# A Mamba block between two 4-bit feed-forward layers: f_n written tile by tile between the gates, and the block scaling of x moved from the front of an iteration to its end

## The chip, the core and the metric

The kernel runs on one core of a Trainium2 chip. Such a core has a matrix engine (TensorE, PE in the profile), a vector engine (VectorE, DVE), an activation engine (ScalarE, ACT), a general one (GpSimd, POOL) and a queue for transfers (SyncE, SP). Each runs its own list of instructions in order, and they wait for one another by semaphores. The metric is the device time of one execution in microseconds.

## The reference

The input is x of 16 sequences x 256 tokens x 128 features, float32. Three layers follow each other, each on a layer norm of its input:

```python
x = x + 0.5 * ffn(layernorm(x))      # 4-bit feed-forward, 128 -> 352 -> 128
x = x + mamba(layernorm(x))          # selective state space, 256 channels, 16 states
x = x + 0.5 * ffn(layernorm(x))

def fp4_quant_dequant(x):            # blocks of 16 along the last axis
    scale = max(max|xb| / 6, 1e-12)
    idx = searchsorted(_MID, |xb / scale|)
    return _GRID[idx] * sign(xb) * scale      # _GRID = 0 .5 1 1.5 2 3 4 6

def ffn(x):
    gate, y = q(x) @ q(w_gate).T, q(x) @ q(w_up).T
    h = silu(gate) * y
    return q(h) @ q(w_down).T                 # q = fp4_quant_dequant

# mamba, per channel d and state n, over the tokens t:
h[t] = exp(dt[t] * A) * h[t-1] + dt[t] * x[t] * B[t];  y[t] = sum_n h[t] * C[t]
```

## The kernel before

**Pipeline.** The sequences go through a software pipeline whose iterations are numbered i = -5 to 19. In iterations 0 to 15 the state space layer of sequence i runs. The feed-forward layers run in four stages, one iteration apart: `start` (statistics for the layer norm), `head` (x is normalized into f_n, quantized and transposed), `body` (gate and up products, h = silu(gate) * up, quantization of h), `end` (down product and residual sum). Each stage works on tiles of 128 tokens: a sequence has two for the first layer and two for the second, and as a second layer runs some iterations behind a first one, a stage has four tiles in the middle of the run and two at its start and end. Heads have four tiles in iterations 2 to 11, bodies in 3 to 12.

**State space part.** The 16 states are worked through in eight chunks of two. For chunk c VectorE makes `dBx` for the chunk ahead (`dBx_chunk`, both states in one product of 1,024 columns) and scans both states (`scan_state(k, c, j)`, j = 0, 1, 512 columns each). The decays of a scan come from ScalarE (`dA`), for eleven of the 16 states through two PSUM buffers (`dA_ps`) and for five, (1,1), (2,0), (2,1), (3,0) and (4,0), through SBUF (`dA_sb`, made ahead). A `dA` for a PSUM buffer waits for the scan that read it before. GpSimd multiplies a finished chunk by C (`hC_chunk`), and TensorE sums it in PSUM (`sum_states`).

**Quantization of x.** It is a chain across engines, one instruction on each. ScalarE writes f_n (`normalize`). VectorE takes the block maxima (`block_max`, x_am) and makes scales and their inverses (`scales`, x_inv and x_sc). GpSimd multiplies f_n by x_inv (`by_block`, into x_xn). ScalarE makes the magnitude x_m in bfloat16 (`magnitude`). VectorE rounds with two additions (`add_big`, `take_big`, into x_q). GpSimd multiplies by x_sc (`by_block`, x_xn again). TensorE transposes into u_ps, ScalarE copies to xqT, and TensorE multiplies by the weights (`gate_up`). h goes through a chain of the same kind (h_am, h_inv, h_xn, h_m, h_q, h_xn), with 704 columns for two tiles and 1,408 for four.

**Order.** It is written by hand: each engine has a function `iteration(k)` whose calls stand in the order in which they run, and between chunks of the state space part stand the pieces of the other stages. On GpSimd position c of the loop handles chunk c - 1. SyncE brings B and C of a chunk pair to all partitions by a transfer (`bring_BC`).

## Time and profile before

| | |
|---|---|
| median of 3 runs | 809.58 us (808.76 to 810.99) |
| the profiled execution | 809.93 us, its span 807.9 us |
| VectorE busy | 718.8 us, 89% of the span |
| TensorE busy | 577.5 us, 71% |
| GpSimd busy | 563.5 us, 70% |
| ScalarE busy | 525.3 us, 65% |
| TensorE's granted clock | 0.852 of full speed, mean |
| DMA | 73.5 MB, mean 91 GB/s |

The span runs from the first instruction to the last; the time of the execution is a little longer. Busy times count the engine's instructions from start to end. An instruction that has been issued and stands for something other than a semaphore counts as busy. The first scan starts at 84.02 us and the last ends at 756.38 us. The 16 iterations between them last from 35 to 45 us. "L670" is line 670 of the kernel before. VectorE's spans overlap a little, as the end of one lies behind the start of the next: what an instruction costs in a row of others is the distance from its start to the next start.

### The profile page before, as it was taken

How to read it: one execution, taken by the hardware profiler on the slowest of the kernel's cores; microseconds unless marked ns; L12 is line 12 of the kernel's file. 1: busy time of each engine (PE TensorE's matmuls, PEld its weight loads, DVE VectorE, ACT ScalarE, POOL GpSimd, SP SyncE). 2: the span in 40 equal slices, each digit the busy share in tenths (PEclk: the TensorE clock that was granted, in tenths of full speed). 3: DMA queues.
4: the chain of work that ended last, by engine and by line, in shares of the span. 5: the costliest groups of instructions: out<-in, count | busy, mean ns of one | idle time of the engine just before them, and what ended most of it. 6: DMA issues, size and time to landing. Idle time of an engine off the chain costs nothing. (4 is left out here: it accounts for less than half of the span.)

```text
span 807.9 us, 9307 instructions
## 1 busy us (share of the span) xinstructions
PE 577.5 (71%) x2903; PEld 441.9 (55%) x2903; DVE 718.8 (89%) x1025; ACT 525.3 (65%) x1158; POOL 563.5 (70%) x380
## 2 busy tenths in 40 slices
PE   2657778787776768587787677785887858666555
PEld 1344556565554647465565556574756647555443
DVE  6342989999999999999999999999999998999742
ACT  3454867677776676867767766768677666764442
POOL 3341769686868777777868687777787786877532
PEclk9868888889898979899898979798989889887675
DMA  3004241524141413332332414233333224430000
GB/s 82 0 7 142 77 163 55 162 75 143 60 157 52 161 63 107 116 107 105 92 94 76 148 53 150 74 107 110 107 104 114 65 80 131 151 101 18 7 13 13
DMA packets 30093, 73.54 MB, mean 91 GB/s; under 512 B 3324, under 2 KB 13661, under 8 KB 30045
## 3 DMA queue, kind: packets, MB, share of 16 engines
q1 hardware_dynamic: 29056, 72.53, 28.0%
q8 instruction: 23, 0.38, 0.2%
q10 hardware_dynamic: 988, 0.43, 0.2%
q14 instruction: 26, 0.20, 0.1%
HBM read 70.33 MB, written 2.62 MB: 90 GB/s over the span
## 5 line engine op out<-in xcount | busy, mean ns | idle before, releaser
L358 POOL TENSOR_TENSOR hC<-hs,BC 128x1024 f32<-128x1024 f32 x128 | 359.8, 2811 | 30.5 <-DVE hs L670 29.2
L670 DVE TENSOR_TENSOR_SCAN hs<-dA_ps,dBx 128x512 f32<-128x512 f32 x176 | 211.2, 1207 | 5.8 <-ACT dA_ps L440 5.6
L440 ACT ACTIVATE dA_ps<-dt,negA 128x255 f32<-128x255 f32 x352 | 151.9, 467 | 56.7 <-DVE hs L670 56.4
L833 PE MATMUL y_ps<-ident,hC 128*128 128x128 f32 x1024 | 144.6, 288 | 17.0 <-POOL hC L358 16.7
L650 DVE TENSOR_TENSOR dBx<-BC,dtx_ps 128x1024 f32<-128x1024 f32 x128 | 152.7, 1193 | 0.0
L833 PEld LDWEIGHTS y_ps<-ident,hC 128*128 128x128 f32 x1024 | 125.8, 150 | 31.7 <-POOL hC L358 22.4
L670 DVE TENSOR_TENSOR_SCAN hs<-dA_sb,dBx 128x512 f32<-128x512 f32 x80 | 110.0, 1407 | 0.0
L847 PE MATMUL f_ps<-wguT,xqT 128*128 128x352 f32 x64 | 35.7, 649 | 63.0 <-ACT xc L497 63.0
L350 POOL TENSOR_TENSOR x_xn<-x_q,x_sc 128x256 f32<-128x256 f32 (+1 forms) x22 | 18.1, 821 | 84.3 <-DVE x_q L591 82.5
L854 PE MATMUL f_ps<-ident,h_xn 128*128 128x128 f32 (+1 forms) x128 | 24.4, 301 | 65.6 <-ACT hqT L475 51.4
L875 PE MATMUL a_ps<-nT,inT 128*128 128x256 f32 x256 | 70.5, 437 | 0.0
L440 ACT ACTIVATE dA_sb<-dt,negA 128x255 f32<-128x255 f32 x160 | 68.5, 496 | 0.0
L875 PEld LDWEIGHTS a_ps<-nT,inT 128*128 128x128 f32 x256 | 59.3, 232 | 11.9
L946 PE MATMUL f_ps<-wdT,hqT 128*128 128x128 f32 (+1 forms) x384 | 60.2, 323 | 2.7 <-ACT hqT L475 2.7
L339 POOL TENSOR_TENSOR f_rstd<-f_mv,eps 128x2 f32<-128x2 f32 (+1 forms) x22 | 22.2, 1010 | 55.3 <-DVE f_mv L631 55.3
L946 PEld LDWEIGHTS f_ps<-wdT,hqT 128*128 128x128 f32 (+1 forms) x384 | 56.7, 234 | 5.3 <-ACT hqT L475 5.0
L854 PEld LDWEIGHTS f_ps<-ident,h_xn 128*128 128x128 f32 (+1 forms) x128 | 14.6, 141 | 74.7 <-ACT hqT L475 56.2
L847 PEld LDWEIGHTS f_ps<-wguT,xqT 128*128 128x128 f32 x64 | 15.2, 268 | 72.6 <-ACT zs L493 65.3
L350 POOL TENSOR_TENSOR h_xn<-h_q,h_sc 128x704 f32<-128x704 f32 (+1 forms) x22 | 42.6, 1937 | 8.0 <-DVE h_q L591 8.0
L717 DVE TENSOR_TENSOR h<-sg,up 128x704 f32<-128x704 f32 (+1 forms) x22 | 26.4, 1202 | 22.7 <-ACT up L468 22.7
L350 POOL TENSOR_TENSOR h_xn<-h,h_inv 128x704 f32<-128x704 f32 (+1 forms) x22 | 42.6, 1935 | 4.8 <-DVE h_inv L581 4.8
L543 ACT COPY dt<-a_ps 128x512 f32<-128x512 f32 x16 | 9.4, 586 | 55.8 <-PE a_ps L958 55.8
(144 smaller groups left out, 1193.8 us busy)
## 6 DMA issues: line engine op xcount, KB each, us to landing
BC<-bc_rows SPq DMA_DIRECT2D x64, 1024.0 KB, 6.1
fx<-in_L_attn_x_dram SPq DMA_DIRECT2D x16, 128.0 KB, 2.1
out_dram<-yo SPq DMA_DIRECT2D x16, 128.0 KB, 1.9
bc_rows<-bc SPq DMA_DIRECT2D x16, 32.0 KB, 1.5
in_raw<-in_L_attn_in_proj_w_dram ACTq DMA_DIRECT2D x1, 256.0 KB
sg<-in_L_ffn_w_down_dram SPq DMA_DIRECT2D x1, 176.0 KB, 3.2
sg<-in_L_ffn_w_gate_dram SPq DMA_DIRECT2D x2, 64.0 KB, 3.4
op_raw<-n_L_attn_out_proj_w_dram ACTq DMA_DIRECT2D x1, 128.0 KB
```

The lines of the kernel that those rows point to most:

```text
L339: nc.gpsimd.tensor_tensor(rs[:, a:b], mv[:, a:b, 1], eps[:, a:b], ALU.add).then_inc(S[name + "_var"], 1)
L350: nc.gpsimd.tensor_tensor(blocks(dst), blocks(src), per_block(scale, nb), ALU.mult).then_inc(S[done], 1)
L358: nc.gpsimd.tensor_tensor(hC[b][:], hs[b][:], C.unsqueeze(2).to_broadcast([P, CN, NH, L]), ALU.mult).then_inc(S["hC_ok"], 1)
L440: last = nc.scalar.activation(dst[:, hh, 1:L], dt[p][:, hh, 1:L], ACT.Exp, scale=negA[:, hh, s:s + 1])
L650: nc.vector.tensor_tensor(dBx[c % 2][:], BC[g][:, 0, at:at + CN, :].unsqueeze(2).to_broadcast([P, CN, NH, L]), dtx_ps[:].unsqueeze(1).to_b ...
L670: nc.vector.tensor_tensor_scan(hs[s][:, j].rearrange(flat), dA.rearrange(flat), dBx[c % 2][:, j].rearrange(flat), 0.0, ALU.mult, ALU.add). ...
L717: nc.vector.tensor_tensor(h[:, ba:bb], sg[:, ba:bb], up[:, ba:bb], ALU.mult).then_inc(S["h_ready"], 1)
L833: last = nc.tensor.matmul(y_ps[:, t, hh * P:(hh + 1) * P], hC[c % RING][:, j, hh, t * P:(t + 1) * P], ident[:], is_transpose=True, start=F ...
L847: nc.tensor.matmul(g[:, 0:FI], lhsT, wguT[:, 0, :], start=True, stop=True)
L854: last = nc.tensor.transpose(hidden_banks[q][0:rows, t * P:(t + 1) * P], h_xn[:, t, r:r + rows], ident[:])
L875: last = nc.tensor.matmul(a_ps[:, hh, :], inT[:, hh * TAPS + q, :], nT[:, q:q + L], start=(q == 0), stop=(q == TAPS - 1))
L946: last = nc.tensor.matmul(f_ps[:, t, :], hqT[0:rows, q, t * P:(t + 1) * P], wdT[0:rows, q, :], start=(q == 0), stop=(q == NF - 1))
```

## The change

Of the quantization of x, only the place in the iteration changes; each instruction is the same and there are as many. On VectorE the maxima go from behind chunk 0 to behind the maxima of h after chunk 4, the scales from chunk 1 to ahead of the scales of h, and the two roundings from chunk 5 to behind the residual sums in chunk 6. On GpSimd the first product of x goes from position 1 to position 6, and the second from position 6 to position 7. ScalarE makes the magnitude of x in chunk 6 and writes f_n two tiles at a time between the gates, with one semaphore count a tile, rather than all of it at the start. TensorE transposes x after it has summed chunk 5.

```diff
@@ GpSimd, iteration(k) @@
                 for c in range(NC):
+                    if c == 7 and k.head:
+                        a, b = k.head
+                        by_block(x_xn[:, a:b], x_q[:, a:b], x_sc[:, a:b], (b - a) * XB, "x_round", feeds(i - 1), "x_quant")
                     if c == 7 and k.norm:
                         layer_norm(p_mv, p_rstd, p_shift, 0, TS, "p", norms(i))
                     if c == 6 and k.head:
                         a, b = k.head
-                        by_block(x_xn[:, a:b], x_q[:, a:b], x_sc[:, a:b], (b - a) * XB, "x_round", feeds(i - 1), "x_quant")
+                        wait_past(pool, "x_trans", feeds(i - 2))
+                        by_block(x_xn[:, a:b], f_n[:, a:b], x_inv[:, a:b], (b - a) * XB, "x_inv", feeds(i - 1), "x_norm")
                     if k.has_chunk(c - 1):
                         hC_chunk(k, c - 1)
...
-                    if c == 1 and k.head:
-                        a, b = k.head
-                        wait_past(pool, "x_trans", feeds(i - 2))
-                        by_block(x_xn[:, a:b], f_n[:, a:b], x_inv[:, a:b], (b - a) * XB, "x_inv", feeds(i - 1), "x_norm")
@@ ScalarE @@
+            def normalize_tile(dst, src, scale, shift, t):
+                return nc.scalar.activation(dst[:, t, :], src[:, t, :], ACT.Identity, scale=scale[:, t:t + 1],
+                                            bias=shift[:, t:t + 1])
...
+            def f_tiles(k, a, b):
+
+                for t in range(a, b):
+                    normalize_tile(f_n, fx[(k.n - 1) % RING], f_rstd, f_shift, t).then_inc(S["f_norm"], 1)
...
                 if k.head:
                     ha, hb = k.head
-                    normalize(f_n, fx[(n - 1) % RING], f_rstd, f_shift, ha, hb, "f", feeds(i - 1))
+                    act.wait_ge(S["f_shift"], feeds(i - 1))
...
                 if k.body:
-                    for t in range(a, b):
+                    gate_up(k, a)
+                f_tiles(k, ha, min(ha + 2, hb))
+                if k.body:
+                    gate_up(k, a + 1)
+                f_tiles(k, min(ha + 2, hb), hb)
+                if k.body:
+                    for t in range(a + 2, b):
                         gate_up(k, t)
...
                 dA(k, 5, 0)
-                if k.head:
-                    magnitude(x_m[:, ha:hb], x_xn[:, ha:hb], "x", feeds(i - 1))
...
                 dA(k, 6, 0)
+                if k.head:
+                    magnitude(x_m[:, ha:hb], x_xn[:, ha:hb], "x", feeds(i - 1))
                 dA(k, 6, 1)
@@ VectorE, iteration(k) @@
                 scan_state(k, 0, 1)
-                if k.head:
-                    block_max(x_am[:, a:b], f_n[:, a:b], "f_norm", "x_amax", F)
 
                 scan_state(k, 1, 0)
                 dBx_chunk(k, 2)
-                if k.head:
-                    scales(x_am[:, a:b], x_sc[:, a:b], x_inv[:, a:b], "x", F)
                 scan_state(k, 1, 1)
...
                     block_max(h_am[:, ba:bb], h[:, ba:bb], "h_ready", "h_amax", BF)
+                if k.head:
+                    dve.wait_ge(S["f_norm"], tiles_before(i))
+                    nc.vector.tensor_reduce(x_am[:, a:b].rearrange("p t b -> p (t b)"), blocks(f_n[:, a:b]), AX.X, ALU.max,
+                                            apply_absolute_value=True).then_inc(S["x_amax"], 1)
 
                 scan_state(k, 5, 0)
                 dBx_chunk(k, 6)
-                if k.head:
-                    add_big(x_xn[:, a:b], x_m[:, a:b], x_q[:, a:b], "x", F)
...
+                scan_state(k, 5, 1)
                 if k.head:
-                    take_big(x_m[:, a:b], x_q[:, a:b], "x", F)
-                scan_state(k, 5, 1)
+                    scales(x_am[:, a:b], x_sc[:, a:b], x_inv[:, a:b], "x", F)
...
                     last.then_inc(S["f_res"], 1)
+                if k.head:
+                    add_big(x_xn[:, a:b], x_m[:, a:b], x_q[:, a:b], "x", F)
+                    take_big(x_m[:, a:b], x_q[:, a:b], "x", F)
                 scan_state(k, 6, 1)
@@ TensorE, iteration(k) @@
                 sum_states(k, 4)
+
+
+                sum_states(k, 5)
                 if k.head:
                     ha, hb = k.head
                     pe.wait_ge(S["x_quant"], feeds(i - 1))
...
                     last.then_inc(S["x_trans"], 1)
-
-
-                sum_states(k, 5)
```

The instructions of VectorE around chunks 0 to 2 of an iteration with four tiles, before: from the last scan of chunk 0 to the product dBx for chunk 3.

```order
L670 SCALAR_TENSOR_TENSOR hs<-dA_ps,dBx 128x512
L636 TENSOR_REDUCE x_am<-f_n 128x32
L670 SCALAR_TENSOR_TENSOR hs<-dA_ps,dBx 128x512
L650 TENSOR_TENSOR dBx<-BC,dtx_ps 128x1024
L578 TENSOR_SCALAR x_inv<-x_am 128x32
L579 TENSOR_SCALAR x_sc<-x_am 128x32
L581 RECIPROCAL x_inv<-x_inv 128x32
L670 SCALAR_TENSOR_TENSOR hs<-dA_sb_1,dBx 128x512
L670 SCALAR_TENSOR_TENSOR hs<-dA_sb_0,dBx 128x512
L650 TENSOR_TENSOR dBx<-BC,dtx_ps 128x1024
```

The same place now:

```order
L686 SCALAR_TENSOR_TENSOR hs<-dA_ps,dBx 128x512 x2
L666 TENSOR_TENSOR dBx<-BC,dtx_ps 128x1024
L686 SCALAR_TENSOR_TENSOR hs<-dA_sb_1,dBx 128x512
L686 SCALAR_TENSOR_TENSOR hs<-dA_sb_0,dBx 128x512
L666 TENSOR_TENSOR dBx<-BC,dtx_ps 128x1024
```

The maxima and the three scale instructions are gone, and the first scan that reads dA_sb stands directly behind dBx.

VectorE around chunk 6 before, from the scales of h to the last scan of the chunk:

```order
L578 TENSOR_SCALAR h_inv<-h_am 128x88
L579 TENSOR_SCALAR h_sc<-h_am 128x88
L581 RECIPROCAL h_inv<-h_inv 128x88
L670 SCALAR_TENSOR_TENSOR hs<-dA_ps,dBx 128x512
L650 TENSOR_TENSOR dBx<-BC,dtx_ps 128x1024
L741 TENSOR_TENSOR fx<-g_ps,x_2 128x256
L749 SCALAR_TENSOR_TENSOR yo<-f_ps,fx 128x256
L752 SCALAR_TENSOR_TENSOR x_1<-f_ps,fx 128x256
L670 SCALAR_TENSOR_TENSOR hs<-dA_ps,dBx 128x512
```

And now, from the scale of h to the same scan:

```order
L595 TENSOR_SCALAR h_sc<-h_am 128x88
L597 RECIPROCAL h_inv<-h_inv 128x88
L686 SCALAR_TENSOR_TENSOR hs<-dA_ps,dBx 128x512
L666 TENSOR_TENSOR dBx<-BC,dtx_ps 128x1024
L755 TENSOR_TENSOR fx<-g_ps,x_2 128x256
L763 SCALAR_TENSOR_TENSOR yo<-f_ps,fx 128x256
L766 SCALAR_TENSOR_TENSOR x_1<-f_ps,fx 128x256
L603 SCALAR_TENSOR_TENSOR x_q<-x_m,x_xn 128x512
L607 SCALAR_TENSOR_TENSOR x_q<-x_m,x_q 128x512
L686 SCALAR_TENSOR_TENSOR hs<-dA_ps,dBx 128x512
```

The two roundings of x stand between the residual sums and the last scan of chunk 6.

GpSimd over the back half of an iteration before, from hC of chunks 1 to 4 to the layer norm of the state space input:

```order
L358 TENSOR_TENSOR hC<-hs,BC 128x1024 x4
L350 TENSOR_TENSOR x_xn<-x_q,x_sc 128x512
L358 TENSOR_TENSOR hC<-hs,BC 128x1024
L350 TENSOR_TENSOR h_xn<-h,h_inv 128x1408
L339 TENSOR_TENSOR p_rstd<-p_mv,eps 128x2
```

The same place now, with hC of chunks 0 to 4 in its first row:

```order
L358 TENSOR_TENSOR hC<-hs,BC 128x1024 x5
L350 TENSOR_TENSOR x_xn<-f_n,x_inv 128x512
L358 TENSOR_TENSOR hC<-hs,BC 128x1024
L350 TENSOR_TENSOR h_xn<-h,h_inv 128x1408
L350 TENSOR_TENSOR x_xn<-x_q,x_sc 128x512
L339 TENSOR_TENSOR p_rstd<-p_mv,eps 128x2
```

The first product of x stands ahead of hC of chunk 5, and the second behind the product of h by its inverse scales.

## Rows read from the trace of the kernel before

**Rows 1.** Windows: from:to, length, then busy us of PE, PEld, DVE, ACT, POOL.

```profile
84.02:756.38 672.36, 501.94 (x2650) 392.58 (x2650) 660.84 (x868) 463.15 (x1028) 520.50 (x314) 0.87 0.31 100
377.38:421.82 44.44, 33.28 (x181) 25.86 (x181) 43.93 (x59) 31.04 (x68) 34.66 (x21) 0.88 0.33 102
```

**Rows 2.** VectorE's waits, 333 to 689 us: total us, times, longest.

```profile
DVE hs L670 <- ACT dA_ps L440: 2.1, 5, 0.9
```

**Rows 3.** Timeline, VectorE, front of the iteration: start us, us, instruction.

```profile
380.73 0.66 DVE L636 TENSOR_REDUCE x_am<-f_n 128x32 f32<-128x512 f32 x1
381.31 1.21 DVE L670 TENSOR_TENSOR_SCAN hs<-dA_ps,dBx 128x512 f32<-128x512 f32 x1
...
383.55 1.64 DVE L578 TENSOR_SCALAR x_inv<-x_am 128x32 f32<-128x32 f32 x1
385.11 0.17 DVE L579 TENSOR_SCALAR x_sc<-x_am 128x32 f32<-128x32 f32 x1
385.23 0.35 DVE L581 RECIPROCAL x_inv<-x_inv 128x32 f32<-128x32 f32 x1
385.50 3.09 DVE L670 TENSOR_TENSOR_SCAN hs<-dA_sb,dBx 128x512 f32<-128x512 f32 x2
388.51 1.19 DVE L650 TENSOR_TENSOR dBx<-BC,dtx_ps 128x1024 f32<-128x1024 f32 x1
```

**Rows 4.** Timeline, GpSimd, the same front.

```profile
380.26 2.60 POOL L350 TENSOR_TENSOR h_xn<-h_q,h_sc 128x1408 f32<-128x1408 f32 x1
382.81 2.36 POOL L358 TENSOR_TENSOR hC<-hs,BC 128x1024 f32<-128x1024 f32 x1
385.73 1.78 POOL L350 TENSOR_TENSOR x_xn<-f_n,x_inv 128x512 f32<-128x512 f32 x1 [0.57 <-DVE x_inv L581]
```

**Rows 5.** Timeline, VectorE, back of the iteration.

```profile
403.88 0.69 DVE L587 SCALAR_TENSOR_TENSOR x_q<-x_m,x_xn 128x512 f32<-128x512 bf16 x1
404.48 0.68 DVE L727 SCALAR_TENSOR_TENSOR sp_lost<-a_ps,sp_exp 128x512 f32<-128x512 f32 x1
...
406.82 0.18 DVE L578 TENSOR_SCALAR h_inv<-h_am 128x88 f32<-128x88 f32 x1
...
410.84 1.21 DVE L670 TENSOR_TENSOR_SCAN hs<-dA_ps,dBx 128x512 f32<-128x512 f32 x1
...
413.69 1.22 DVE L670 TENSOR_TENSOR_SCAN hs<-dA_ps,dBx 128x512 f32<-128x512 f32 x1 [0.39 <-ACT dA_ps L440]
...
415.95 2.10 DVE L587 SCALAR_TENSOR_TENSOR h_q<-h_m,h_xn 128x1408 f32<-128x1408 bf16 x1
```

**Rows 6.** Timeline, GpSimd, the same back.

```profile
405.85 1.06 POOL L350 TENSOR_TENSOR x_xn<-x_q,x_sc 128x512 f32<-128x512 f32 x1 [3.56 <-DVE x_q L591]
406.98 2.36 POOL L358 TENSOR_TENSOR hC<-hs,BC 128x1024 f32<-128x1024 f32 x1
409.30 2.59 POOL L350 TENSOR_TENSOR h_xn<-h,h_inv 128x1408 f32<-128x1408 f32 x1
...
414.22 2.35 POOL L358 TENSOR_TENSOR hC<-hs,BC 128x1024 f32<-128x1024 f32 x1
```

**Rows 7.** Timeline, TensorE, the transposes of x.

```profile
411.66 0.60 PE L973 MATMUL u_ps<-ident,x_xn 128*128 128x128 f32 x4
```

**Rows 8.** Timeline, ScalarE, the copy xqT and what follows.

```profile
412.30 0.59 ACT L546 COPY xqT<-u_ps 128x512 f32<-128x512 f32 x1 [0.72 <-PE u_ps L973]
412.78 0.88 ACT L440 ACTIVATE dA_ps<-dt,negA 128x255 f32<-128x255 f32 x2
```

**Rows 9.** Timeline, GpSimd, third iteration of the filling, two tiles.

```profile
33.59 0.62 POOL L350 TENSOR_TENSOR x_xn<-x_q,x_sc 128x256 f32<-128x256 f32 x1 [6.08 <-DVE x_q L591]
34.17 1.39 POOL L350 TENSOR_TENSOR h_xn<-h,h_inv 128x704 f32<-128x704 f32 x1
```

**Rows 10.** Timeline, draining, VectorE's sum and ScalarE's copy xqT.

```profile
784.39 0.42 DVE L749 SCALAR_TENSOR_TENSOR yo<-f_ps,fx 128x256 f32<-128x256 f32 x1 [2.87 <-PE f_ps L946]
784.82 0.37 ACT L546 COPY xqT<-u_ps 128x256 f32<-128x256 f32 x1 [3.45 <-PE u_ps L973]
```

More of the change, by code:

```diff
@@ L459, in normalize @@
                 for t in range(a, b):
[L460 to L461 removed]
+                    last = normalize_tile(dst, src, scale, shift, t)
                 last.then_inc(S[name + "_norm"], 1)
+            def f_tiles(k, a, b):
+                for t in range(a, b):
+                    normalize_tile(f_n, fx[(k.n - 1) % RING], f_rstd, f_shift, t).then_inc(S["f_norm"], 1)
             def gate_up(k, t):
```

4 lines of the change are left out of this document (2 added, 2 removed).

## The prediction

> **What bounds the kernel now.** I read the windows first. Between 84.02 and 756.38 us VectorE is busy 660.84 of 672.36 us, and in one whole iteration (377.38 to 421.82, the one I work with) 43.93 of 44.44; every other engine is at 35 us or less there [rows 1]. The reader should see that VectorE alone sets the pace. Its waits for semaphores between 333 and 689 us are next to nothing, 2.1 us at most for one cause [rows 2]. So what a step costs is what VectorE's own queue does, and the ends (84 us of filling, 51 of draining) are chains of latency.
>
> Then I read VectorE's timeline for instructions that are longer than they need be. The first scale of x (x_inv) takes 1.64 us, and the next one of the same shape 0.17 [rows 3]. It ends when GpSimd's product hC ends (382.81 + 2.36 = 385.17) [rows 4]. The two scans behind it take 3.09 us, about 0.8 more than two of 1.2 that overlap; the second one stands until GpSimd's x_xn product is over (385.73 + 1.78 = 387.51), and that product is itself 0.7 longer than the 1.06 of its equal at 405.85 [rows 3, 4, 6]. The rounding of h at 415.95 takes 2.10: it starts to work when hC of 414.22 ends (416.57) [rows 5, 6]. The pattern: a VectorE instruction with both inputs in SBUF (scans from dA_sb, h, both roundings), or a tensor_scalar in SBUF, and a GpSimd product exclude each other for their whole length, and who stands waiting goes next. Scans from PSUM, dBx, the maxima and the PSUM products do not take part. VectorE's "busy" thus holds some 2.7 us of standing per iteration: 1.47 + 0.8 + 0.45. The change moves instructions of exactly this kind.
>
> **The change, front half of an iteration.** Shifts are against before; minus is earlier. The maximum of x goes: 381.31 - 380.73 = 0.58 [rows 3]. The three scale instructions go: 383.55 to 385.50, 1.95. But the scan that follows them now asks for the port at 383.55 - 0.58 = 382.97, and hC holds it from 382.81 to 385.17 [rows 4]. The scan stands as x_inv stood, and starts at 385.08 instead of 385.50. What is really saved is the second scan's stand, as GpSimd has no x_xn product there any more: two scans at 1.1 put dBx at 387.26 where it was at 388.51. **-1.25.** The next hC started when those scans let go, so the pattern up to h is the same, only shifted. Of 2.53 us taken out, half is a wait that another instruction inherits.
>
> **Back half.** The maximum of x is added behind that of h: +0.58. It is a reduction, which ran beside GpSimd's products unhindered. Two roundings of x go from between dBx and the scan of chunk 5: 404.48 - 403.88 = 0.60 each, -1.20 [rows 5]. The scales of x come in before those of h, with GpSimd idle there: 0.08 + 0.12 + 0.27 from the front rows (385.23 to 385.50 is the last) = +0.47. So up to the residual sums VectorE is at -1.25 + 0.58 - 1.20 + 0.47 = **-1.40**.
>
> The roundings of x now stand before the last scan of chunk 6, which began at 410.84; the first asks for the port at 409.44. GpSimd: x_inv begins at 406.82 - 1.87 = 404.95, its reciprocal 0.2 later, and x_xn 0.50 after the reciprocal starts (385.73 against 385.23 [rows 3, 4]), so 405.65. It takes 1.06, hC 2.32 from start to start, and at 409.0 the product of h by its scales begins: 2.59, to 411.57 [rows 6]. Before, the same product stood at 409.30, with VectorE on instructions that need no port. Now the rounding stands behind it: 409.44 to 411.55, **+2.1**. Did it come a little earlier than the product, the second rounding would stand instead, for 2.6. Then the two roundings, 1.25. The last scan of chunk 6 starts at 409.44 + 2.1 + 1.25 = 412.8 instead of 410.84: **+1.95**.
>
> **What follows it.** GpSimd's layer norm and its hC of chunk 6 hang on this scan and the statistics behind it, and move by 1.95: 414.22 becomes 416.17, to 418.52, and the rounding of h starts its work at 418.5 instead of 416.5 [rows 5, 6]. The other path is the quantized x, which was ready long before its use and is now the last thing made. The second rounding starts at 412.15; GpSimd's x_xn 0.77 later (405.85 against 405.08, which is 403.88 + 2 x 0.60), so 412.92 to 413.98; TensorE's four transposes at 414.05 (0.60); ScalarE's copy xqT 0.64 after their start, then dA at +0.48, the scan of chunk 7 at +0.91 [rows 5, 7, 8]: 416.08 instead of 413.69. With 2.25 for scan and dBx the rounding of h is asked for at 418.3. Both paths meet within 0.2 us; the sum takes +1.95 for the iteration and the wait for hC before h shrinks. Nothing comes back after it, since GpSimd's f layer norm and the next hC hang on VectorE's end.
>
> **f_n tile by tile** takes four activations of ScalarE (an estimate of 1.6 us, from the 0.88 of a pair of exponentials [rows 8]) from ahead of the exponentials into the stretch of the gates. That brings TensorE's gates, y3 and the down product forward by about 1 us. VectorE waits for none of these in the steady part [rows 2]: 0. It only keeps the residual sums, now 1.40 earlier, covered. Without that cover they would cost up to 1 us.
>
> **Sum.** Nine iterations have four tiles of x and of h: 9 x 1.95 = 17.6. In the other seven x or h has two tiles, its product takes 1.39 instead of 2.59 [rows 9] and what is taken and put back is about half. The same sum gives -0.7 before the roundings and a stand of about 1.05; I take 1.1 for five, 1.7 for the one with two tiles of x and four of h, and 0 for the first, whose end is set by the late dt: 7. Filling: x is rounded after the scales of h, so in the third iteration GpSimd's x_xn, at 33.59 before, waits for the maximum (0.45), the scales, its own first product (0.62), ScalarE and then for the h product (1.39) ahead of the rounding. I get 36.65, +3.0, and everything after hangs on it; the next two have cover. Draining: in two iterations the roundings of x come after the residual sum, which waits for the down product [rows 10]; xqT at 784.82 came right behind 784.39, and now sum, two roundings, product (0.62) and transposes lie between: 2.3 and, with x's magnitude out of ScalarE's way, 2.0. So 17.6 + 7 + 3.0 + 4.3 = 31.9. The profiled execution took 809.93 (span 807.9), the median is 809.58: 841.8 and 841.5. I say 841.
>
> **Bounds.** The stand of a rounding of x is not in the trace. From below it is 0 (then x_xn stands behind the h product and only the xqT path is late: +0.5 an iteration); from above it is the second rounding's full 2.59 plus a late xqT, +0.9 more an iteration. I take 2.1, as the rounding of h, same operands, stood exactly to the end of a product [rows 5, 6].
>
> The Trainium skill (Perfetto Trace Analysis, GPSIMD Engine Instruction) says that a GpSimd span in a profile is unreliable and to time it by spacing of starts. Here the product of h spans 2.60 and the next one starts 2.55 later, and hC 2.36 against 2.32 [rows 4, 6]. By that rule each stand is 0.05 shorter, 1 us in all; the sum stays.
>
> The skill's SBUF page (SBUF — State Buffer, Who interferes with whom) says that the shared pair is an exclusive lock held for the whole instruction, and that issue order decides who blocks. If the order of issue let VectorE in first, its own stand would be nil and GpSimd's product would be late; that is the rival of 823 below, and the row of 415.95 is against it.
>
> **Rivals.** *Faster, 792.* The stands in the front (1.47 + 0.8 = 2.3) vanish and are not inherited, because VectorE reaches the port ahead of hC; 9 x 2.3 + 6 x 0.7 = 25 gained, 7 lost at the ends. For it: the scan misses the gap between two GpSimd products by only 0.16 us (382.97 against 382.81). Against: then the next scan waits for hC instead, and the rounding of x still meets the product of h. It decides if no stand over 1 us shows at the roundings of x. Chance 0.06.
> *Only the late x, 823.* The roundings do not stand; 9 x 0.5 + 7 x 0.2 + 7.3 = 13. A variant with nothing in the iterations gives 817. For it: I infer the exclusion for 512 elements from 1,408. Chance 0.15.
> *ScalarE becomes the bound, 856.* Copy xqT, magnitude of h, p_n and the exponentials follow each other; if xqT comes 1 us later than worked out, each of the 16 iterations pays 0.9. For it: the paths are 0.2 apart. Against: ScalarE ends its iteration early enough. Chance 0.15.
> *No change.* ScalarE's earlier start buys what the roundings cost. Against it are rows 2. Chance 0.02.
> *Main, 841:* 0.62.
>
> **Numbers.** Under 0.3% (2.4 us) a measurement of this kernel tells no change. Slower 0.92, same 0.02, faster 0.06. The range runs from 821, which takes in most of the case of 823, to 856; outside it are the faster case and about 0.08 of the tails.
>
> **What would show it.** In the changed trace: the first scan from dA_sb lasts about 3.2 us or starts with such a stand; x_inv takes 0.17 in place of 1.64; the first rounding of x takes 2.7 instead of 0.69, or the second does; the scan of chunk 7 is released by dA_ps; a four-tile iteration lasts 46.4. I am wrong if the roundings of x take 0.7 in the steady part, or if the iteration is under 44.4.

## The result and the profile after

The changed kernel takes 837.25 us (median of 4 runs, 836.55 to 837.94), the kernel before took 810.29 us (808.76 to 811.07) beside it on the same chip. The ratio is 1.034 with an interval of 1.032 to 1.036: slower by 3.4%. The profiled execution took 837.0 us, its span is 835.2. The prediction said 841, with a range of 821 to 856.

Where the time is, in parts of the span: up to the first scan 84.75 us (before 84.02), from the first scan to the end of the last 696.21 (672.36), behind it 54.24 (51.52). That is +0.7, +23.9 and +2.7.

The windows of the changed kernel, scan stretch and the same whole iteration as in [rows 1] (from:to, length, busy us of PE, PEld, DVE, ACT, POOL, granted clock, DMA share, GB/s):

```profile
84.75:780.96 696.21, 524.48 (x2650) 403.69 (x2650) 678.35 (x868) 465.22 (x1029) 509.88 (x315) 0.85 0.29 96
387.96:434.33 46.37, 36.22 (x182) 28.25 (x182) 45.33 (x58) 31.16 (x68) 33.82 (x21) 0.84 0.30 98
```

VectorE is still the busy one. In the scan stretch it has the same number of instructions as before, is busy for 17.5 us more and idle for 6.3 us more. Its timeline, front of that iteration (start us, us, instruction):

```profile
393.55 4.38 DVE L686 TENSOR_TENSOR_SCAN hs<-dA_sb,dBx 128x512 f32<-128x512 f32 x2
397.85 1.19 DVE L666 TENSOR_TENSOR dBx<-BC,dtx_ps 128x1024 f32<-128x1024 f32 x1
```

GpSimd in the same stretch:

```profile
390.83 2.59 POOL L350 TENSOR_TENSOR h_xn<-h_q,h_sc 128x1408 f32<-128x1408 f32 x1
393.38 2.35 POOL L358 TENSOR_TENSOR hC<-hs,BC 128x1024 f32<-128x1024 f32 x1
396.89 3.20 POOL L358 TENSOR_TENSOR hC<-hs,BC 128x1024 f32<-128x1024 f32 x1 [1.16 <-DVE hs L686]
```

The two scans last 4.38 us. They stand until hC ends at 395.73, and the next hC stands for them: 3.20 where an undisturbed one takes 2.35. (In the kernel before, the hC of this place took 3.27, so this part is not new.) What the scans inherited is the wait that x_inv had in [rows 3]. VectorE, back of the iteration:

```profile
415.53 0.16 DVE L594 TENSOR_SCALAR x_inv<-x_am 128x32 f32<-128x32 f32 x1
...
418.98 0.42 DVE L755 TENSOR_TENSOR fx<-g_ps,x 128x256 f32<-128x256 f32 x1
...
419.98 2.73 DVE L603 SCALAR_TENSOR_TENSOR x_q<-x_m,x_xn 128x512 f32<-128x512 bf16 x1
422.74 0.69 DVE L607 SCALAR_TENSOR_TENSOR x_q<-x_m,x_q 128x512 f32<-128x512 bf16 x1
423.35 1.21 DVE L686 TENSOR_TENSOR_SCAN hs<-dA_ps,dBx 128x512 f32<-128x512 f32 x1
...
426.71 1.22 DVE L686 TENSOR_TENSOR_SCAN hs<-dA_ps,dBx 128x512 f32<-128x512 f32 x1 [0.89 <-ACT dA_ps L440]
...
428.96 1.62 DVE L603 SCALAR_TENSOR_TENSOR h_q<-h_m,h_xn 128x1408 f32<-128x1408 bf16 x1
```

GpSimd beside it:

```profile
416.22 1.06 POOL L350 TENSOR_TENSOR x_xn<-f_n,x_inv 128x512 f32<-128x512 f32 x1 [4.61 <-DVE x_inv L597]
417.24 2.37 POOL L358 TENSOR_TENSOR hC<-hs,BC 128x1024 f32<-128x1024 f32 x1
419.57 2.59 POOL L350 TENSOR_TENSOR h_xn<-h,h_inv 128x1408 f32<-128x1408 f32 x1
423.51 1.06 POOL L350 TENSOR_TENSOR x_xn<-x_q,x_sc 128x512 f32<-128x512 f32 x1 [1.35 <-DVE x_q L607]
```

The reader is to see that the first rounding of x starts at 419.98, 0.41 behind the product of h, and that it and the product end half a microsecond apart (422.71 and 422.16). Its equal behind it takes 0.69. Over the ten iterations with four tiles of x the first rounding takes 2.56 us in the mean (instructions, busy us, mean ns):

```profile
L603 DVE SCALAR_TENSOR_TENSOR x_q<-x_m,x_xn 128x512 f32<-128x512 bf16 x10 | 25.6, 2556 | 0.0
```

It is 2.62 to 3.05 in i = 3 to 11. In i = 2, where h has two tiles, the first takes 0.81 and the second 1.76: there the first gets through and the second stands.

Shifts against the same iteration before, which starts at 377.38 (all counted from the start of the iteration): residual sums -1.45 (31.02 us into it, before 32.47), last scan of chunk 6 +1.93, scan of chunk 7 +2.43, next iteration +1.93. The last half microsecond comes back at the rounding of h: 1.62 where it took 2.10 [rows 5].

### The profile page after: what moved, and what is told of

It is laid out like the page before. It is cut to its first block and busy times, and to the rows that moved or that the text cites. A ratio compares the mean times of both kernels' runs of the same rounds, so it can differ in the third digit from the quotient of the medians.

```text
span 835.2 us, 9328 instructions
## 1 busy us (share of the span) xinstructions
PE 602.2 (72%) x2903; PEld 453.1 (54%) x2903; DVE 735.2 (88%) x1025; ACT 525.6 (63%) x1158; POOL 552.2 (66%) x380
## 3 DMA queue, kind: packets, MB, share of 16 engines
HBM read 70.33 MB, written 2.62 MB: 87 GB/s over the span
## 5 line engine op out<-in xcount | busy, mean ns | idle before, releaser
L850 PE MATMUL y_ps<-ident,hC 128*128 128x128 f32 x1024 | 149.1, 297 | 13.9 <-POOL hC L358 13.9
L850 PEld LDWEIGHTS y_ps<-ident,hC 128*128 128x128 f32 x1024 | 132.1, 155 | 27.1 <-POOL hC L358 17.8
L686 DVE TENSOR_TENSOR_SCAN hs<-dA_sb,dBx 128x512 f32<-128x512 f32 x80 | 124.2, 1584 | 0.0
L350 POOL TENSOR_TENSOR x_xn<-f_n,x_inv 128x256 f32<-128x256 f32 (+1 forms) x22 | 18.1, 822 | 105.0 <-DVE x_inv L597 105.0
L963 PE MATMUL f_ps<-wdT,hqT 128*128 128x128 f32 (+1 forms) x384 | 63.1, 334 | 2.7 <-ACT hqT L483 2.7
L892 PE MATMUL a_ps<-nT,inT 128*128 128x256 f32 x256 | 64.2, 407 | 0.0
L963 PEld LDWEIGHTS f_ps<-wdT,hqT 128*128 128x128 f32 (+1 forms) x384 | 60.3, 247 | 5.1 <-ACT hqT L483 4.8
L892 PEld LDWEIGHTS a_ps<-nT,inT 128*128 128x128 f32 x256 | 54.6, 213 | 9.9
L562 ACT COPY xqT<-u_ps 128x256 f32<-128x256 f32 (+1 forms) x22 | 10.3, 469 | 73.6 <-PE u_ps L993 73.6
L864 PE MATMUL g_ps<-wguT,xqT 128*128 128x352 f32 x64 | 40.9, 736 | 12.4 <-ACT xqT L562 12.1
```

The source lines that it names most:

```text
L350: nc.gpsimd.tensor_tensor(blocks(dst), blocks(src), per_block(scale, nb), ALU.mult).then_inc(S[done], 1)
L686: nc.vector.tensor_tensor_scan(hs[s][:, j].rearrange(flat), dA.rearrange(flat), dBx[c % 2][:, j].rearrange(flat), 0.0, ALU.mult, ALU.add). ...
L850: last = nc.tensor.matmul(y_ps[:, t, hh * P:(hh + 1) * P], hC[c % RING][:, j, hh, t * P:(t + 1) * P], ident[:], is_transpose=True, start=F ...
L864: nc.tensor.matmul(g[:, 0:FI], lhsT, wguT[:, 0, :], start=True, stop=True)
L892: last = nc.tensor.matmul(a_ps[:, hh, :], inT[:, hh * TAPS + q, :], nT[:, q:q + L], start=(q == 0), stop=(q == TAPS - 1))
L963: last = nc.tensor.matmul(f_ps[:, t, :], hqT[0:rows, q, t * P:(t + 1) * P], wdT[0:rows, q, :], start=(q == 0), stop=(q == NF - 1))
```

## The experiments

Each kernel ran on the same chip as runs of the kernel before, and ratios are against those. "Iteration" is that of i = 7 in the profiled execution: 44.44 us before, 46.37 after the change. "To first scan", "scans" and "behind" are the three parts of its span. The edits are given in short form, without most arguments and semaphores.

| kernel | median us | ratio (interval) | iteration | to first scan | scans | behind |
|---|---|---|---|---|---|---|
| before | 808.75 to 810.29 | 1 | 44.44 | 84.02 | 672.36 | 51.52 |
| after | 837.25 | 1.034 (1.032 to 1.036) | 46.37 | 84.75 | 696.21 | 54.24 |
| late_round | 832.64 | 1.029 (1.026 to 1.032) | 45.48 | 84.59 | 686.99 | 55.6 |
| psum_operand | 820.19 | 1.013 (1.011 to 1.016) | 44.98 | 84.12 | 678.81 | 56.2 |
| swap_pool | 829.61 | 1.026 (1.024 to 1.028) | 46.07 | 84.70 | 687.73 | 54.8 |
| fn_start | 838.78 | 1.036 (1.034 to 1.039) | 46.37 | 85.18 | 694.80 | 58.3 |
| ends_old | 834.04 | 1.031 (1.027 to 1.035) | 46.38 | 84.80 | 697.52 | 53.7 |
| scales_late | 836.52 | 1.035 (1.032 to 1.039) | 47.76 | 82.08 | 702.33 | 49.0 |
| stats_first | 803.96 | 0.994 (0.992 to 0.995) | 44.51 | 80.11 | 671.92 | 50.0 |
| both | 841.67 | 1.039 (1.037 to 1.041) | 47.78 | 82.37 | 707.88 | 51.8 |
| mid_front | 808.26 | 0.998 (0.996 to 1.000) | 44.80 | 84.26 | 670.92 | 51.5 |
| mid_tiles | 805.04 | 0.994 (0.992 to 0.997) | 44.46 | 81.72 | 671.60 | 49.1 |
| mid_tiles_stats | 801.38 | 0.989 (0.987 to 0.992) | 44.43 | 81.02 | 669.01 | 50.0 |
| dA_first | 790.31 | 0.975 (0.972 to 0.978) | 43.31 | 81.93 | 657.44 | 50.3 |

### Is it the meeting of the rounding with GpSimd's product?

**late_round**, the kernel before with nothing but the late roundings:

```diff
-  chunk 5: add_big(x); sp_lost; take_big(x)
+  chunk 6, behind the residual sums: add_big(x); take_big(x)
   GpSimd:  by_block(x_xn, x_q, x_sc) in position 6 -> 7
   TensorE: transposes of x behind sum_states(k, 4) -> (k, 5)
```

> The kernel before with one part of the change: only the two roundings of x (and what hangs on them, the second product of x and the transposes) stand late. Theory A (VectorE instructions with two SBUF inputs and GpSimd products exclude each other, and the late roundings meet the product of h): maxima and scales stay in front, so the stands of 1.5 and 0.8 us there stay. The late rounding is asked for at 409.6 on the clock of the iteration of before, and GpSimd holds the port until about 410.65: a stand of about 1.0 us, the last scan of chunk 6 is 1.05 late, an iteration of four tiles lasts 45.5 instead of 44.44. Total about 825. Rival B (the late quantized x is what costs, through the copy xqT and the decays behind it; the port has nothing to do with it): the roundings take 0.7 and 0.7, the iteration lasts 46.4 as in the changed kernel. Rival C (the front half of the change costs): no loss in the iterations here, about 810.

The iteration is 45.48. Its rounding and GpSimd's product:

```profile
416.90 1.61 DVE L587 SCALAR_TENSOR_TENSOR x_q<-x_m,x_xn 128x512 f32<-128x512 bf16 x1
418.54 0.69 DVE L591 SCALAR_TENSOR_TENSOR x_q<-x_m,x_q 128x512 f32<-128x512 bf16 x1
```

```profile
415.37 2.58 POOL L350 TENSOR_TENSOR h_xn<-h,h_inv 128x1408 f32<-128x1408 f32 x1
```

The rounding comes 1.53 into the product and stands about 1.0, what is left of it. In the changed kernel it comes 0.41 in and stands 2.1. So the stand is what is left of the product, and a small shift decides its size. Here GpSimd has done x's first product in the front, and the product of h starts 30.72 us into the iteration; in the changed kernel it starts at 31.61, just ahead of the rounding. The rounding itself is asked for at nearly the same point, 32.25 here and 32.02 there. The size of the iteration was as expected, the total 7.6 us above the 825: the scans account for 14.6 of the 24 and the draining for 4, which I had set too low, and the profiled execution, at 829.26, was the fastest of four (up to 834.32).

**psum_operand**, the changed kernel, its late roundings with their second operand from PSUM. It leaves out the rounding of x wherever an iteration has scans, so its results are wrong; number and shape of the instructions stay.

```diff
-  scalar_tensor_tensor(x_q, x_m, ROUND_HALF, x_xn, max, add)
+  scalar_tensor_tensor(x_q, x_m, ROUND_HALF, dtx_ps, max, add)
-  scalar_tensor_tensor(x_q, x_m, ROUND_HALF, x_q, max, subtract)
+  scalar_tensor_tensor(x_q, x_m, ROUND_HALF, dtx_ps, max, subtract)
```

> The changed kernel, with the second input of both late roundings of x read from PSUM (dtx_ps, same number of elements) instead of SBUF in the iterations that have scans; x is thus not rounded there, the instructions stay the same in number, kind and length. Theory A: with one input in SBUF the roundings no longer exclude GpSimd: 0.7 us each, in place of 2.7 and 0.7, though GpSimd is in the middle of the product of h. The last scan of chunk 6 starts 2.0 us earlier. The second product of x then waits for the product of h and the copy xqT sets the scan of chunk 7, so that an iteration gets back 1.5 of the 2.0: 44.9 instead of 46.4; total about 823. Rival B (the stand is no matter of operands but of anything else at this place): the first rounding still takes 2.7 and the total stays at 837.

VectorE, then GpSimd:

```profile
411.86 0.68 DVE L772 SCALAR_TENSOR_TENSOR x_q<-x_m,dtx_ps 128x512 f32<-128x512 bf16 x1
...
417.19 1.22 DVE L686 TENSOR_TENSOR_SCAN hs<-dA_ps,dBx 128x512 f32<-128x512 f32 x1 [1.55 <-ACT dA_ps L440]
```

```profile
411.44 2.59 POOL L350 TENSOR_TENSOR h_xn<-h,h_inv 128x1408 f32<-128x1408 f32 x1
413.99 1.06 POOL L350 TENSOR_TENSOR x_xn<-x_q,x_sc 128x512 f32<-128x512 f32 x1
```

Started 0.42 into the same product, at the same point of the iteration, the rounding takes 0.68. Nothing but its second operand, and where that lies, has changed, so it is an exclusion over SBUF reads and not the engine's speed or the place in the queue. The Trainium skill (SBUF — State Buffer, Who interferes with whom) says that a VectorE instruction with at most one SBUF input, outside its 2-port modes, does not contend with GpSimd, and that one with two contends with a GpSimd instruction that reads SBUF; 0.68 against 2.73 agrees. What is left is the rival of 823 from the prediction, an x that is merely late: 44.98 an iteration, with a wait of 1.55 for dA. The total, 820.19, is 3 us under the 823 that I expected.

**swap_pool**, the changed kernel with GpSimd's second product of x ahead of that of h:

```diff
   GpSimd, position 6, behind by_block(x_xn, f_n, x_inv) and hC:
+  by_block(x_xn, x_q, x_sc)      # "x_quant", was in position 7
   by_block(h_xn, h, h_inv)       # "h_norm"
```

> The changed kernel with GpSimd's second product of x put ahead of the product of h by its inverse scales (behind hC of chunk 5) instead of behind it. Theory A: GpSimd then stands idle when the roundings of x are asked for, and they take 0.7 each; the last scan of chunk 6 starts about where it did before the change. But the product of h is late by 2.8 us, and with it GpSimd's layer norm and the hC of chunk 6, which the rounding of h meets: the stand moves there, an iteration lasts about 46.1, total 832 to 837. Rival (the stand at the roundings of x is a loss of its own and goes away with it): an iteration of 44.4, total about 813.

Here the roundings of x take 0.68 and 0.69. GpSimd waits 1.85 for them, the product of h starts at 418.07, 34.5 us into the iteration instead of 31.6, and hC of chunk 6 (at 38.5) is late for the rounding of h (VectorE, then GpSimd):

```profile
422.92 2.96 DVE L603 SCALAR_TENSOR_TENSOR h_q<-h_m,h_xn 128x1408 f32<-128x1408 bf16 x1
```

```profile
422.04 2.35 POOL L358 TENSOR_TENSOR hC<-hs,BC 128x1024 f32<-128x1024 f32 x1
```

The stand is back as the rounding of h's, 2.96 in place of 1.6, with a wait for dA of 1.30 ahead of it. An iteration of 46.07 against 46.37: the order of two products on GpSimd decides who stands, and changes little in the length of the iteration. That was expected (46.1); the total, 829.61, is 2.4 us under the range.

### Does f_n tile by tile matter, or x's place at the ends?

**fn_start**, the changed kernel with all of f_n at the start of the iteration again:

```diff
+  act.wait_ge(f_shift); f_tiles(k, ha, hb)      # all of f_n, ahead of dA(1, 0)
-  gate_up(k, a); f_tiles(2); gate_up(k, a+1); f_tiles(2)
+  gate_up(k, a); gate_up(k, a+1)
```

> The changed kernel with f_n written all at the start of an iteration again. Theory: nothing changes in the iterations with scans, since VectorE waits for nothing there that is earlier by it (46.4 stays). At the ends ScalarE's table load for the gates is no longer hidden ahead of the wait for f_shift: two to four iterations there are each about 1.3 us longer, so total 839 to 842. Rival (tile by tile is worth its microsecond in each iteration): 850 or more. Rival 2 (no table load is hidden by it): 837.

838.78 against 837.25, the intervals overlap, and the iteration is 46.37 in both. There f_n tile by tile is worth nothing, as the prediction had it. The total lies between the theory (839 to 842) and the second rival (837) and doesn't decide between them. Behind the last scan the two profiled executions are 4 us apart (58.3 and 54.2), against 1.4 less in the scans; 1.3 of the 4 are the first down product there, which took 2.93 in place of 1.60.

**ends_old**, the changed kernel with the old places of x and f_n in iterations without scans (each moved call gets `if k.has_chunk(0)`, its old one `if not k.has_chunk(0)`).

> The changed kernel wherever an iteration has scans; in the iterations without scans (filling and draining) x's maxima, scales, products, magnitude and roundings and f_n stand where they stood before the change. Theory (the ends cost what the draining of the changed trace is longer, 2.7 us, plus 0.7 of filling, as the roundings behind the residual sum put x's product and the transposes on the chain): 833.5 to 835, scan stretch still 696, four-tile iteration still 46.4. Rival (the longer draining is the clock or the gates, not x's place): 837, the time of the changed kernel.

Inconclusive in its time, since its runs go from 830.5 to 837.8. The profiled execution is the slowest of the four (mean granted clock 0.827; 0.837 and 0.841 in the two fastest), and it shows why little came back in that one: in the first of the two draining iterations in question xqT stands right behind the residual sum again (15.56 and 15.13 us behind the last scan), but the down product ahead of the sum took 2.93 where it took 1.60 before and after the change, and the sum itself came 2 us later. The granted clock of the stretch behind the last scan is 0.62, that of the kernel before 0.67 (0.63 after the change).

### Can x's steps be late without a meeting, and what bounds the kernel then?

**scales_late**, the kernel before with maxima, scales and first product of x late, the roundings where GpSimd does nothing for h:

```diff
   VectorE: block_max(x) behind dBx of chunk 2; scales(x) behind scan(5, 0)
            add_big(x); take_big(x) behind sp_lost, ahead of scan(5, 1)
   GpSimd:  by_block(x_xn, f_n, x_inv) behind hC of chunk 4
   ScalarE: magnitude(x) behind sp_ln, ahead of hqT
```

> The kernel before, but in iterations with scans x's maxima stand ahead of the second scan of chunk 1 (so they lie in the time in which VectorE stands for GpSimd's hC anyway), its scales behind the first scan of chunk 5, its first product on GpSimd behind the hC of chunk 4, and both roundings behind the softplus repair, ahead of the last scan of chunk 5: nothing of x stands where GpSimd works on h. Theory (only the meeting with GpSimd's h product made the change slow; taking the scales and the product out of the front gains 1.25, the scales cost 0.47 late): 43.7 to 43.9 us in a four-tile iteration against 44.44, total 799 to 802. Rival (each stand taken away comes up behind another instruction, as in the front of the changed kernel): 44.3 to 44.5 in an iteration, total 807 to 810.

Both theories fell: it is as slow as the changed kernel. VectorE had part of its gain, the residual sums are asked for 0.39 earlier, and then it waits: 1.48 us for the down product, 1.59 for dt and 1.31 for dA. The chain of ScalarE and TensorE in the same iteration:

```profile
410.39 0.63 ACT L410 ACTIVATE x_m<-x_xn 128x512 bf16<-128x512 f32 x1 [1.53 <-POOL x_xn L350]
...
412.68 0.58 ACT L475 COPY hqT<-f_ps 96x512 f32<-96x512 f32 x1 [0.69 <-PE f_ps L862]
421.89 0.59 ACT L545 COPY dt<-a_ps 128x512 f32<-128x512 f32 x1 [7.07 <-PE a_ps L966]
423.20 0.59 ACT L548 COPY xqT<-u_ps 128x512 f32<-128x512 f32 x1 [0.72 <-PE u_ps L981]
```

```profile
414.14 4.26 PE L954 MATMUL f_ps<-wdT,hqT 128*128 128x128 f32 x24
```

VectorE at its end:

```profile
424.60 1.22 DVE L672 TENSOR_TENSOR_SCAN hs<-dA_ps,dBx 128x512 f32<-128x512 f32 x1 [1.31 <-ACT dA_ps L440]
```

ScalarE's magnitude of x waits 1.53 for GpSimd, with the copies hqT (the transposed h, the input of the down product) queued behind it: first hqT 26.46 us into the iteration, before 25.23. The down product waits for hqT, starts at 29.67 instead of 27.22, and takes 4.26 us instead of 2.91. The softplus sum, dt, the transposes of x, xqT and dA of chunk 7 are queued behind it in this order, and the scan of chunk 7 comes at 40.13 instead of 36.32. So the kernel before has a second chain, hqT to dA, with next to no slack. The 0.39 at its scan of chunk 7 [rows 5] was its mark.

**stats_first**, the kernel before with the statistics of f ahead of the first rounding of h:

```diff
-  add_big(h); stats(f); take_big(h)
+  stats(f); add_big(h); take_big(h)
```

> The kernel before with one exchange on VectorE: the statistics of f ahead of h's first rounding instead of behind it, so that the stand of that rounding for hC is filled with work that takes no part in the exclusion. Theory (a rounding stands until the product that runs is over, and reductions do not): first rounding of h 1.6 in place of 2.10, iteration 43.95 in place of 44.44, total 802 to 804. Rival (a rounding with these operands simply takes 2.1, or the f layer norm that GpSimd does then meets the roundings instead and they stand for it): 44.4, total 808 to 810.

803.96, as expected, for another reason. The stand of the rounding is gone, but the scan of chunk 7 now waits for dA:

```profile
409.10 1.22 DVE L670 TENSOR_TENSOR_SCAN hs<-dA_ps,dBx 128x512 f32<-128x512 f32 x1 [1.13 <-ACT dA_ps L440]
...
412.55 1.59 DVE L587 SCALAR_TENSOR_TENSOR h_q<-h_m,h_xn 128x1408 f32<-128x1408 bf16 x1
```

The iteration is 44.51, and the scan stretch 671.9 where it was 672.4: nothing was won there. Of the 5.9 us, 3.9 lie ahead of the first scan and 1.5 behind the last, in iterations that are chains of latency. That f's layer norm, one rounding earlier there, gives them is my reading and wasn't tried by itself.

**both**, the last two together. They don't add up, and both numbers that I had for it were missed: with scales_late in it the second chain is the bound, and the iteration stays at its 47.8.

> The two edits of the last two kernels together. Theory (they work at different places and add up): 43.2 to 43.5 us in a four-tile iteration, total 794 to 797. Rival (one eats the other, as the earlier x lets GpSimd start its h product and hC earlier and the stand of h's rounding is gone already): 43.7 to 43.9, total 800 to 802.

**mid_front**, scales_late with the scales of x and GpSimd's first product one chunk earlier, so that ScalarE finds its magnitude's input ready:

```diff
   VectorE: scales(x) behind scan(4, 1), ahead of h = sg * up
   GpSimd:  by_block(x_xn, f_n, x_inv) ahead of hC of chunk 4
```

> As scales_late, but x's scales stand behind the last scan of chunk 4, ahead of h's product on VectorE, and x's first product on GpSimd ahead of the hC of chunk 4, three microseconds earlier, so that ScalarE's magnitude of x finds its input ready and hqT is not held behind it. Theory (scales_late was slow because ScalarE waited at that magnitude until 25.92 and hqT, the down product, dt and xqT all came 1.2 to 3.8 late; VectorE's own queue had gained what it should): hqT at 24.3 in the iteration, no wait of VectorE for f_ps, 43.5 to 43.8 us in a four-tile iteration, total 797 to 802. Rival (TensorE's down product falls to the lower clock, 4.3 us in place of 2.9, whatever is done ahead of it, once its chain moves): 44.4 or more, total 808 to 825.

28 us of scales_late are gone, so the late input of the waiting magnitude was its cause. In total it is the kernel before again, not faster. But its iterations come in two kinds, in turns: 43.75 to 44.0 us (i = 6, 8 and 10), about what the theory said, and 44.4 to 44.8 (i = 5, 7, 9 and 11), the number of the rival, though not by its mechanism, as the down product takes 2.91 there. What differs is the clock of TensorE's gate and up products. Their windows in i = 6 and i = 7 (columns as above):

```profile
342.47:346.30 3.83, 3.83 (x14) 2.43 (x15) 3.83 (x4) 2.17 (x6) 2.84 (x1) 1.00 0.00 0
386.22:392.72 6.50, 6.50 (x14) 3.94 (x15) 6.50 (x7) 2.17 (x6) 5.34 (x2) 0.58 0.00 0
```

They start 9.29 us into the iteration in both. At full clock hqT comes at 23.41, even ahead of the 24.3 that I had expected, and the iteration takes 43.75, though the down product then falls to 0.80 of full clock and takes 3.53. At 0.58 hqT comes at 26.08, and the iteration takes 44.80; there the magnitude, which the kernel before has at 20.12 us, in time that ScalarE waited through, also adds its 0.5 to the chain. In the kernel before, these products run at 0.59 to 0.69 in i = 4 to 11. What makes the clock change in turns is open.

**mid_tiles**, in iterations with scans the changed kernel's f_n, with maxima, scales and first product of x around chunk 4 and the roundings behind sp_lost; **mid_tiles_stats**, the same with stats_first:

```diff
   VectorE: block_max(x); scales(x) behind scan(4, 1), ahead of h
            add_big(x); take_big(x) behind sp_lost
+           stats(f) ahead of add_big(h)              # mid_tiles_stats alone
   ScalarE: f_n two tiles at a time between the gates; magnitude(x) behind sp_ln
```

> The changed kernel's f_n, tile by tile between the gates, with x's maxima and scales behind the last scan of chunk 4 ahead of h's product, its first product on GpSimd ahead of the hC of chunk 4, and both roundings where the kernel before has them (around the softplus repair). Filling and draining iterations as before the change. Theory (f_n tile by tile is harmless, the place of the roundings is all): VectorE reaches the residual sums 1.25 earlier than before, and ScalarE's chain is 1.0 earlier as in the changed kernel: 43.2 to 43.7 us in a four-tile iteration, total 794 to 801. Rival (x's steps stand for h's product or hC wherever they are put late, or TensorE's clock takes the 1.0 back): 44.4 or more, total 808 and above.

> mid_tiles with the statistics of f ahead of h's first rounding as in stats_first. Theory (in stats_first the half microsecond of VectorE was real, but the scan of chunk 7 then waited for dA behind xqT; with TensorE's chain earlier it shows in full): 0.4 to 0.5 us less in an iteration than mid_tiles, and 4 to 6 us less in filling and draining, total 784 to 793. Rival (the chain over xqT is the bound in both): the iteration of mid_tiles, total 4 to 6 us under it.

805.04 and 801.38, both faster than the kernel before. But the iteration is 44.4 in both, so my numbers for it were missed. Two things held it. The first is VectorE's own queue: in mid_tiles it asks for the residual sums at 32.48, where the kernel before does (32.47), and not 1.25 earlier. Maxima and scales cost 1.17 in their new place, so the gain of the front is spent before it gets there. The second is the rival of a bound over xqT: the scan of chunk 7 waits for dA for 0.76 in mid_tiles and 1.01 in mid_tiles_stats, where the statistics had freed VectorE. In mid_tiles_stats (TensorE, ScalarE, VectorE):

```profile
399.25 4.25 PE L975 MATMUL f_ps<-wdT,hqT 128*128 128x128 f32 x24
```

```profile
408.30 0.59 ACT L568 COPY xqT<-u_ps 128x512 f32<-128x512 f32 x1 [0.72 <-PE u_ps L1002]
408.78 0.88 ACT L440 ACTIVATE dA_ps<-dt,negA 128x255 f32<-128x255 f32 x2
```

```profile
409.69 1.22 DVE L692 TENSOR_TENSOR_SCAN hs<-dA_ps,dBx 128x512 f32<-128x512 f32 x1 [1.01 <-ACT dA_ps L440]
```

hqT starts 1.2 us earlier in the iteration than before, the down product 1.0 earlier, and it ends 0.36 later.

**dA_first**, mid_tiles_stats with one line moved on ScalarE. The decay of chunk 7 needs neither dt of the next sequence nor xqT; it only stood behind them.

```diff
   dA(k, 6, 1)
+  dA(k, 7, 0)
   copy dt; copy xqT
-  dA(k, 7, 0)
```

> mid_tiles_stats with one more exchange, on ScalarE: the exponentials of chunk 7's first state ahead of the copies dt and xqT instead of behind them. In mid_tiles_stats VectorE was ready for the scan of chunk 7 at 35.66 us of the iteration and had it at 36.68, as dA stood behind dt (33.98) and xqT (35.29), and these behind a down product on TensorE that took 4.26 us at the lower clock against 2.91 in the kernel before. Theory (this wait is what is left of the bound): scan of chunk 7 at 35.7, 43.3 to 43.6 us in a four-tile iteration, scan stretch 9 to 15 us shorter than 669.0, total 786 to 793. Rival (the chain over xqT sets the next gates and h as well, so VectorE's wait only moves to h or to the residual sums): 44.3 to 44.5, total 799 to 803.

```profile
403.22 0.67 DVE L793 TENSOR_TENSOR dtx_ps<-a_ps,xc 128x512 f32<-128x512 f32 x1
403.80 1.21 DVE L692 TENSOR_TENSOR_SCAN hs<-dA_ps,dBx 128x512 f32<-128x512 f32 x1
```

The scan starts right behind dtx. The iteration is 43.31, the scan stretch 15 us shorter than that of the kernel before, and the whole 2.5% faster, the best of all. Iteration and total are where the theory had them. The line was moved in this combination alone; what it gives the kernel before, or the changed one, was not run.

## Why the prediction was right, and where it wasn't

- **Front, -1.25, a wait inherited.** Right: dBx comes 9.89 us into the iteration, before 11.13. The scans took the stand of x_inv, which is down to 0.16.
- **Up to the residual sums, -1.40.** -1.45.
- **The stand of the rounding, 2.1, then the two roundings; last scan of chunk 6 +1.95.** 2.76 from start to start, less the 0.71 that it is in psum_operand, is 2.05; the scan +1.93. late_round and psum_operand show the cause on the chip.
- **xqT path, scan of chunk 7 +2.39, and the rounding of h giving the rest back.** +2.43, and 1.62 in place of 2.10.
- **Iteration 46.4, nine times 1.95.** 46.37. The nine iterations with four tiles of both grew by 18.9 us (398.4 to 417.3), where the sum had 17.6. Of the 1.3 more, 0.9 lie in i = 5 and 10, which grew by 2.39. There the path over xqT was longer: the transposes of x took 1.12 us at a granted clock of 0.50, where i = 7 has 0.66 at 1.00, and xqT came at 37.81 in place of 37.35.

```profile
331.42 1.12 PE L993 MATMUL u_ps<-ident,x_xn 128*128 128x128 f32 x4 [2.91 <-POOL x_xn L350]
```

- **The other seven, 7 us.** Mis-sized: 4.9. The one with two tiles of x and four of h grew by 1.68 (1.7 was said). The first shrank by 0.56. The other five, at 1.1 each, should have given 5.5, and gave 3.8, from 0.0 to 1.09. Why they gave less stays open.
- **Filling, +3.0.** The step missed, by its second half. xqT of the third iteration did come 3.7 late, but "everything after hangs on it" was wrong: the first scan is 0.7 late. Three things gave it back. One is a table load of ScalarE, in the changed kernel

```profile
42.12 1.28 ACT L475 ACT_TABLE_LOAD   x1 [2.16 <-PE u_ps L865]
43.71 0.46 ACT L475 ACTIVATE sg<-g_ps 128x352 f32<-128x352 f32 x1 [0.31 <-POOL f_shift L345]
```

and in the kernel before

```profile
40.12 0.88 ACT L460 ACTIVATE f_n<-fx,f_shift,f_rstd 128x128 f32<-128x128 f32 x2 [3.75 <-POOL f_shift L345]
41.02 1.28 ACT L467 ACT_TABLE_LOAD   x1
```

Before, f_n (0.88) and the load (1.28) both stood between f_shift and the gate. Now f_n stands behind the first gate, and the load runs ahead of the wait for f_shift, beside GpSimd's layer norm. From 3.7 the lag falls to 1.6 at the next down product. But this is not all gain. In fn_start, with all of f_n in front again, xqT of that iteration is only 2.25 late:

```profile
37.41 0.37 ACT L566 COPY xqT<-u_ps 128x256 f32<-128x256 f32 x1 [3.29 <-PE u_ps L997]
```

Its down product starts at 48.78, 1.8 late, against 48.60 in the changed kernel. So about 1.5 of the 3.7 came from the late f_n itself, which the sum had put at 0, and what it takes out from behind f_shift gives that back and 0.2 more.

The second thing is GpSimd's layer norm. The roundings and second product of x add 0.7 ahead of the one for p_n, but this takes 1.46 us where it took 2.57: before, two of its steps stood for h's roundings. The lag is 1.3 at p_n. The third is that the convolution's matmuls run at a higher clock (before, then after):

```profile
57.83 4.88 PE L875 MATMUL a_ps<-nT,inT 128*128 128x256 f32 x16
```

```profile
59.25 3.62 PE L892 MATMUL a_ps<-nT,inT 128*128 128x256 f32 x16
```

The granted clock between 55 and 64 us is 0.70 before and 0.82 after.

- **Draining, +4.3 (2.3 and 2.0).** Mis-sized: +2.7. The mechanism is there twice. Behind the last scan xqT comes at 15.82 us (before 13.37) and at 31.23 (28.44): +2.45, then +2.79. But the two lags aren't to be added: between them the second iteration's down product is back to +0.53, since f_n and the table load at 800.00 are again out of the way between f_shift and the gate (VectorE, then ScalarE):

```profile
809.50 0.42 DVE L763 SCALAR_TENSOR_TENSOR yo<-f_ps,fx 128x256 f32<-128x256 f32 x1 [2.41 <-PE f_ps L963]
809.84 0.42 DVE L603 SCALAR_TENSOR_TENSOR x_q<-x_m,x_xn 128x256 f32<-128x256 bf16 x1
810.29 0.42 DVE L607 SCALAR_TENSOR_TENSOR x_q<-x_m,x_q 128x256 f32<-128x256 bf16 x1
```

```profile
800.00 1.28 ACT L475 ACT_TABLE_LOAD   x1 [2.16 <-PE u_ps L865]
...
812.19 0.37 ACT L562 COPY xqT<-u_ps 128x256 f32<-128x256 f32 x1 [4.39 <-PE u_ps L993]
```

- **f_n tile by tile, 0.** Right for the iterations (fn_start). At the ends it makes x late and hides the table load, and the prediction had no word for either.

The error of the sum is 27.3 against 31.9: 1.3 too little in the nine, 2.1 too much in the seven, 2.3 in the filling, 1.6 in the draining. The last two are of one kind: a lag was carried on without asking what the same edit takes out of the chain further down. The terms cancel in part, so the 4 us by which the total is off say less than the terms do.

The rivals: nothing spoke for the faster one. The case of 823 turned up in psum_operand, where the stand was taken away, at 820 and with +0.54 an iteration (0.5 was said). ScalarE as the bound did not come in the changed kernel, but its chain over xqT and dA was the right worry, as scales_late fell over it.

## What to carry to other kernels

When a kernel's busiest engine stands for another one's products, look up at each moved instruction where its operands lie and which product runs when it is asked for: here the price was the rest of a 2.6 us product. A small shift on either engine sets how much that is: the product 0.9 us later and the rounding 0.2 earlier made a stand of 1.0 (late_round) one of 2.1. Count what an instruction costs in its new place too: in mid_tiles 1.17 us of maxima and scales ate the 1.25 that their old place gave. Before taking work from an engine that is 99% busy, look for the wait, however short, that shows a second chain at its heels (0.39 us here), and for what in that chain stands in line without need; one exchanged line on ScalarE was worth more (11 us, in the one combination in which it ran) than the moves of the quantization before it. And a lag at an end of the program is followed to the last instruction, table loads included, before it is put into a sum.
